# Relative-position attention in a fused transformer kernel: the transfers that read the distance rows back are issued by ACT instead of SP

**Trace summary.** The page is one execution under the profiler, slowest core; times in us unless marked ns, Lnnn a source line. Parts: engine busy times, 40 slices in busy tenths (PEclk is TensorE's granted clock), DMA queues, the critical chain, the costliest instruction groups (busy, mean ns, idle before and its releaser), DMA issues. The chain is left out here.

```text
span 6532.2 us, 113135 instructions
## 1 busy us (share of the span) xinstructions
PE 5127.0 (78%) x33035; PEld 3575.9 (55%) x33132; DVE 4390.1 (67%) x10948; ACT 3190.2 (49%) x5879; POOL 2009.9 (31%) x1367
## 2 busy tenths in 40 slices
PE   6777888867769969969979979965768648596777
PEld 5665555456647737726647737724533435343664
DVE  6997677679967737738867747737645268363774
ACT  6776777677755535537755535541121420203223
POOL 6995111079954314302224324300020000200110
PEclk8999999889989989989989989975579755798888
DMA  1000888600000000000000000000110000100000
GB/s 29 0 0 21 262 267 271 213 15 0 0 11 0 0 14 0 0 9 1 1 11 0 0 14 0 0 8 10 26 26 1 0 14 7 46 0 14 0 0 17
DMA packets 162591, 213.91 MB, mean 33 GB/s; under 512 B 54804, under 2 KB 90984, under 8 KB 162408
## 3 DMA queue, kind: packets, MB, share of 16 engines
q1 hardware_dynamic: 160360, 207.73, 10.5%
q0 software_dynamic: 2048, 4.20, 0.3%
HBM read 104.91 MB, written 106.95 MB: 32 GB/s over the span
## 5 line engine op out<-in xcount | busy, mean ns | idle before, releaser
L1836 POOL TENSOR_TENSOR l0b_S<-l0b_sim 128x1024 f32<-128x1024 f32 x256 | 494.0, 1967 | 149.1 <-ACT l0b_sim L1899 129.3
L1836 POOL TENSOR_TENSOR l0a_S<-l0a_sim 128x1024 f32<-128x1024 f32 x256 | 494.2, 1968 | 81.0 <-ACT l0a_sim L1899 62.5
L1969 DVE SCALAR_TENSOR_TENSOR l0b_w<-l0b_S,l0b_best,l0b_SG 128x1024 f32<-128x1024 f32 x256 | 311.1, 1276 | 8.6 <-ACT l0b_SG L1916 4.1
L1969 DVE SCALAR_TENSOR_TENSOR l0a_w<-l0a_S,l0a_best,l0a_SG 128x1024 f32<-128x1024 f32 x256 | 311.3, 1276 | 8.1 <-ACT l0a_SG L1916 4.4
L1871 PE MATMUL l0a_WT<-ident,l0a_w 128*128 128x128 f32 x2048 | 266.3, 285 | 63.4 <-DVE l0a_w L1969 58.2
L1871 PE MATMUL l0b_WT<-ident,l0b_w 128*128 128x128 f32 x2048 | 265.0, 284 | 64.1 <-DVE l0b_w L1969 58.9
L1871 PEld LDWEIGHTS l0a_WT<-ident,l0a_w 128*128 128x128 f32 x2048 | 235.6, 146 | 108.8 <-DVE l0a_w L1969 108.7
L1871 PEld LDWEIGHTS l0b_WT<-ident,l0b_w 128*128 128x128 f32 x2048 | 234.2, 145 | 109.7 <-DVE l0b_w L1969 109.5
L1916 ACT ACTIVATE l0a_SG<-l0a_S 128x1024 f32<-128x1024 f32 x256 | 260.0, 1024 | 53.1 <-DVE l0a_w L1969 47.6
L1916 ACT ACTIVATE l0b_SG<-l0b_S 128x1024 f32<-128x1024 f32 x256 | 260.0, 1024 | 52.8 <-DVE l0b_w L1969 47.7
L861 DVE CUSTOM_DVE_ANT_0 l0att_S<-l0att_SC,l0att_BD 128x256 f32<-128x256 f32 x512 | 202.9, 420 | 114.4 <-DMA l0att_BD<-shifted_rows 86.5
(11 more groups left out here) (707 smaller groups left out, 14300.9 us busy)
## 6 DMA issues: line engine op xcount, KB each, us to landing
shifted_rows<-l0att_XS SPq DMA_DIRECT2D x256, 384.0 KB, 4.2
l0att_BD<-shifted_rows SPq DMA_DIRECT2D x256, 256.0 KB, 3.7
enter_raw<-L_attn_w SPq DMA_DIRECT2D x4, 512.0 KB, 6.8
token_rows<-l2ar_rows SPq DMA_DIRECT2D x32, 64.0 KB, 1.5
l2ae_wgt<-L_ffn_gate_w SPq DMA_DIRECT2D x32, 64.0 KB, 2.0
l2ae_wut<-L_ffn_up_w SPq DMA_DIRECT2D x32, 64.0 KB, 2.0
l2ae_wdt<-L_ffn_down_w SPq DMA_DIRECT2D x32, 64.0 KB, 2.1
token_rows<-l2br_rows SPq DMA_DIRECT2D x32, 64.0 KB, 1.5
```

The source lines that it names most:

```text
L1836: pool.tensor_tensor(S[:, h, :].rearrange("p (a c) -> p a c", a=NK), a, c, ALU.add).then_inc(sm["summed"], 1)
L1969: dve.scalar_tensor_tensor(w[:, h % W_RING, :], S[:, h, :], best[:, s, h, 7:8], SG[:, h % SG_RING, :], ALU.is_ge, ALU.mult).then_inc(sm["w ...
```

**Timings so far.**

| | us |
|---|---|
| median of 3 runs | 6541.68 (6528.03 to 6549.58) |
| the profiled execution, its own time | 6533.99 |
| its span, first to last instruction | 6532.2 |
| start of the first `keep_rows` to start of the last `shift` of this attention | 640.9 to 1276.1 |

**Task.**

```python
AC = jnp.einsum('bhid,bhjd->bhij', q + u_bias[None, :, None, :], k)
BD = jnp.einsum('bhid,hjd->bhij', q + v_bias[None, :, None, :], rp)
BD = _rel_shift(BD)
attn = jax.nn.softmax((AC + BD) * scale, axis=-1)
out = jnp.einsum('bhij,bhjd->bhid', attn, v)
```

**Change tried.** Reading back moves from SP to ACT. SP issues writes alone. ACT issues both reads of pair j+2 at the end of its step j, behind the second head's exponentials, with the same waits as before.

```diff
@@ SP
-                def read(b, j, t):
-
-                    if exists(b, j):
-                        held(written[j % 2][t], 16 * (8 * b + j // 2 + 1))
-                        held(sm["shifted"], 4 * (16 * b + j - 3))
-                        rows = shifted[j % 8, t].rearrange("r c -> (r c)")[2 * P - 2:2 * P - 2 + 2 * P * (WIN - 1)]
-                        sp.dma_start(BD[:, j % 4, t, :, :],
-                                     rows.rearrange("(r c) -> r c", c=2 * WIN - 2)[:, 0:2 * L]).then_inc(landed[j % 4][t], 16)
-
                 def step(b, j):
                     write(b, j + 3, 0)
-                    read(b, j + 2, 1)
                     write(b, j + 3, 1)
-                    read(b, j + 3, 0)
@@ ACT
+                def read(b, j, t):
+
+                    if rel and exists(b, j):
+                        until(act, written[j % 2][t], 16 * (8 * b + j // 2 + 1))
+                        until(act, sm["shifted"], 4 * (16 * b + j - 3))
+                        rows = shifted[j % 8, t].rearrange("r c -> (r c)")[2 * P - 2:2 * P - 2 + 2 * P * (WIN - 1)]
+                        act.sem_inc(sm["passed"], 1)
+                        act.dma_start(BD[:, j % 4, t, :, :],
+                                     rows.rearrange("(r c) -> r c", c=2 * WIN - 2)[:, 0:2 * L]).then_inc(landed[j % 4][t], 16)
+
...
                     if rel:
                         raise_up(b, j, 1)
+                        read(b, j + 2, 0)
+                        read(b, j + 2, 1)
                     else:
                         keep_strips(b, j + 5)
```

**Outcome.** The edit saved 0.51% of the run time.

The changed kernel takes 6509.81 us (median of 5 runs, 6508.78 to 6516.83), the kernel before 6547.93 (median of 5): ratio 0.9949 by all runs (0.9942 by these medians), 95% interval 0.9931 to 0.9967. It is faster by 0.5%. The forecast, 6535, had the sign and its range holds the time, but the sum was 5 us where the profiled executions differ by 25.2 (span 6532.2 before).

A forecast was written before the change was run, and what follows sets the result against it. The prediction took SP's transfer list, paced by write latency rather than bytes, as the bound, with PE and ACT next. Its sum, -41 saved + 35 on ACT + 1 for first reads = -5 us, gave 6535 us, range 6500 to 6585.

The forecast's parts named there:

- What is taken away: Layer 0 attention: time that ready writes on SP stood behind reads not ready, 41 us (33 to 48).
- the first trip's excess: First loop trip: 15 us above the 73.1 free of late reads; half, 8 us, counted as saved, bounds 0 and 15.
- the steps outside the loop: 15 steps outside the loop go from about 4.9 us to 4.35, saving 8 us.
- What is added: On ACT: two reads a step with their waits, costing 35 us over 128 steps where idle time doesn't cover them.
- B: Hole in ACT's work per step from issuing the reads: 1.1 - 0.4 hidden = 0.7 us, bounds 0.4 and 1.3.
- Waits in front of the reads: ACT's waits for `written` and `shifted` before its reads: held free, over 5 us available and a write landing in 4.2.
- First reads 1 us later: First pair's reads come about 1 us later, as ACT issues them behind two pairs of `keep_rows`: 1 us added.
- rival 2: ACT's queue hides most of the reads' issue; a hole of 0.4 us, -28 us, about 6507; chance 0.22.
- Rival 1: ACT becomes the bound; a hole of 1.3 us gives +61 us, about 6595, deciding from 1.0 on; chance 0.20.
- Rival 3: Reads become late for DVE; at a landing of 6.2 us about +45 us, 6580; chance 0.08.
- Rival 4: No change: the transfers themselves are full at 267 GB/s, so nothing is won, 6542; chance 0.10.
- What would show it: Trace signs: SP's landing waits gone, DVE's read waits nearly gone, ACT issues 0.3 to 0.45 us, tight steps 4.4, trips 77.

The follow-up runs named there:

- the first experiment: Kernel before the change, each read moved behind the write that follows it in SP's list: 6486.74 us, 0.9905; repeated on another chip 6480.70 us, 0.9896.
- act_short: Changed kernel without waits that earlier ACT waits cover and without a count, ACT's loop 277 instructions instead of 341: 6504.77 us, 0.9935.
- the padding alone: Kernel with each read one place later on SP, plus 73 unawaited semaphore increments a trip in ACT's loop: 6507.53 us, 0.9935; repeated 6493.50 us, 0.9920.
- sp_later: Same run as the first experiment: kernel before, each read one write later in SP's list: 6486.74 us, repeated 6480.70 us.
- four issues: Changed kernel with each read of 128 rows cut into two of 64, four issues on ACT a step: 6599.36 us, 1.0086.
- padded: Kernel before the change with 73 unawaited semaphore increments a trip, ACT's loop 341 instructions, transfers still on SP: 6543.17 us, 0.9994.

**Why the prediction was right, and where its sum was wrong.**

The difference between the first experiment and the changed kernel splits the sum: the first has the saving without reads on ACT. All numbers are from the first `shift` of a pair to that of another, us:

| | before | reads later on SP | changed | saving, forecast | saving, measured | given back on ACT |
|---|---|---|---|---|---|---|
| pairs 0 to 7 | 34.2 | 28.4 | 30.5 | } 8 | 5.8 | 2.0 |
| pairs 119 to 127 | 39.1 | 30.8 | 34.5 | } | 8.3 | 3.7 |
| first trip | 88.1 | 74.1 | 77.6 | 8 | 14.0 | 3.5 |
| six later trips | 463.8 | 441.4 | 455.4 | 25 | 22.4 | 14.0 |
| sum | | | | 41 | 50.5 | 23.2 |

The two traces of one chip, reads later and changed, give 26.9 where the last column has 23.2: it is good to some 4 us.

- **The mechanism** was right, and shown: SP's list, not the bytes, set the pace; two orders on SP alone free it. The trip without late reads was forecast 73.1 and is 73.6.
- **What is taken away** was too small, 41 for 50.5, outside its bounds of 33 to 48. The six trips were close; the first trip's excess was nearly all late reads (14 of 15), where I had taken half since "its code is met for the first time", and the steps outside the loop gave 14 for 8.
- **What is added** is the step that failed: "I take 0.4 us as hidden", so B = 0.7 and 35 us. ACT's queue goes ahead further than a part of one exponential: the first issue begins before the second exponential does. By the steps' medians the reads cost 0.41 us in the first kind of tight step (3.75 to 4.16), nothing in the second (3.90 both), 0.06 and 0.07 in two more: 0.54 in eight steps for a forecast of 2.2. If all 128 steps paid that, it would be 9 us for 35; the 110 steps that lie off the branch make some 7.
- **A term that was not in the sum**: ACT's stand at its loop's branch. I had counted what the reads cost in time and not in instructions (268 to 341). The three steps around the branch take 20.2 us in the changed kernel and 18.5 with the reads later on SP (medians), 1.7 with a stand of over 4 among them: most of the stand has room under DVE's own at that place (3.5 and 5.0 us in the earlier trace rows), which every one of these kernels has. The loop goes back six times, and the sums over these differ by 10 us. Not all of that is the stand: `act_short`, with the reads on ACT and no stand, takes 5.7 us less than the changed kernel in the same steps, and the padding alone adds 4.3 in one pair of traces and 7.2 in the other. Hole and branch make 17 of the 23.2 given back.
- **Waits in front of the reads**, held to be free, are a second term that was put at nothing. ACT stands 8.6 us at `keep_rows` in six places that the view of the waits puts down to a `shift`, five of them ahead of 760 us and one in the tail, and with the reads on SP (before, `sp_later`) there are none of this kind. In four of the six (6.0 us) a read of ACT's list was still waiting for its write, which I had counted with 4.2 us and which took 4.7 to 6.0 there; in the two others (2.6 us) a read's issue lasted 1.48 and 0.93 us. The first line is from the view of ACT's waits (640 to 1277 us), the others show one such place: the write issued at 675.94 takes 5.6 us to land, until 681.5, the read goes out 0.1 behind that, and only then does ACT keep rows.

```profile
ACT l0att_XS L761 <- DVE l0att_least L862: 8.6, 6, 2.2
...
681.65 0.33 ACTq L770 DMA_DIRECT2D l0att_BD<-shifted_rows  x1
682.28 0.85 ACT L761 ACTIVATE l0att_XS<-l0att_XP 128x768 f32<-128x768 f32 x1 [1.83 <-DVE l0att_least L862]
```

These places lie where the table gives back 9 us outside the six later trips; what they cost by themselves was not tried.

- **First reads 1 us later**: no. From the first `keep_rows` to the first `shift` it is 8.1 us in both kernels.
- **The rivals.** The time is rival 2's (6507 with B = 0.4), for its reason, the queue hides most of it; but its sum of -28 meets the stage's 27 with a larger saving, a smaller hole and two terms it didn't have. Rival 1 did not come about; four issues show what it looks like. Rival 3: landing 3.5 us, 4.8 us of waits. Rival 4: the rate went past 267 to 276, and to 285 on one queue.
- **The Trainium skill's rule** (DMA: Bandwidth & Descriptors, section "Issuing engines are not separate DMA queues") holds in its own field: the second issuing engine brought nothing that SP alone did not bring better. It doesn't speak of a list that stands at a wait between two issues, and that is what the 268.5 us were.
- **What would show it**: issues 0.34 us in the median (0.3 to 0.45 forecast), tight steps 4.16 (4.4; "under 4.2" was rival 2's sign), later trips 75.9 and the first 77.6 (77).

Both halves of the sum were off to the same side, 9.5 us too little saved and 13 too much paid (36 with the first reads, for 23.2); together they are the 22 us between the forecast -5 and the stage's -27. That the range holds the time is owed to the width left for rival 2, not to the sum.

The best kernel of the study is the one that leaves the reads on SP and moves each one place back: 6480.7 to 6486.7 us, 61 to 71 us under before and, on one chip, 33 under the changed kernel.

**What to carry to other kernels.**

When a queue stands at landings for half of the time, look first at the order of its list: a transfer that is asked for before what it depends on can have landed holds up all that is ready behind it, and moving it back by one place was worth nearly twice what moving it to another engine was. An engine that takes over transfers pays for what its own operations don't cover (two issues of 0.34 us cost 0.4 us at most in a tight step, four of 0.62 about 1.5 more), for the waits that come over with them, and for the instructions in its loop. Price the saving and the cost of such a move apart; here both were off by a fifth or more and to the same side, and within the cost a hole put far too high hid two terms put at nothing.

**What the runs showed of the hardware that was not expected.**

- **ACT's hardware loop stands at its branch when it grows.** With 268 or 277 instructions the next one begins 0.3 us behind the branch at most, with 341 or 373 it is 2.8 to 5.5 us, whether the added ones are reads or bare counts. The Trainium skill (Runtime: NRT & Kernel Launch, section "Instruction fetch mechanics") says that a taken branch to code which the engine no longer holds makes it fetch before it goes on; the stands agree with that. It also gives most engines room for 512 instructions, which 341 are below; no run here shows from which length on the stand comes. That something is fetched there fits the instruction queue of the profile (q14): from 700 to 1200 us it moves 34 to 37 packets in the traces without the stand (35 before) and 54 to 67 in those with it. The lines are those of the changed kernel, `act_short` and `padded`:

```profile
q14 instruction: 62, 0.51, 0.3%
...
q14 instruction: 34, 0.28, 0.1%
...
q14 instruction: 64, 0.52, 0.3%
```

- **A read of 64 rows takes longer to issue on ACT than one of 128**, 0.62 us in the median against 0.34, when four are issued for a step. Whether the form or the crowding does it was not tried.
